# Loading x and the gap's pieces in parts of two rows, released by different steps of a strip

**Profiler page.** One profiled execution on the slowest core, in us unless ns is written; L12 is line 12 of the kernel. 1 busy time (PEld: TensorE's weight loads), 2 busy tenths in 40 slices (PEclk: granted clock), 3 DMA queues, 4 the chain that ended last, 5 costly groups with the idle time before them and its releaser, 6 DMA issues. The chain is left out here.

```text
span 4766.3 us, 226415 instructions
## 1 busy us (share of the span) xinstructions
PE 4007.7 (84%) x99554; PEld 2499.5 (52%) x99554; DVE 3250.6 (68%) x12790; ACT 2926.5 (61%) x4823; POOL 2773.3 (58%) x1847
## 2 busy tenths in 40 slices
PE   0789888888888888888888888889988899356998
PEld 0455555555555555545555555555555555136766
DVE  0587777777777777767777777777777787126333
ACT  4576666676666766757667676666666666002443
POOL 2476766676666767766677776677776777100000
PEclk9999999999998999989999999899999999666999
DMA  9222222222222222222222222222121221773999
GB/s 286 99 94 92 90 78 92 94 94 87 78 93 93 94 94 91 95 73 94 94 91 95 87 88 85 93 59 58 59 59 59 59 59 48 223 256 116 340 340 336
DMA packets 288669, 549.52 MB, mean 115 GB/s; under 512 B 17552, under 2 KB 231856, under 8 KB 273008
## 3 DMA queue, kind: packets, MB, share of 16 engines
q1 hardware_dynamic: 285648, 521.93, 33.1%
q10 hardware_dynamic: 288, 13.11, 1.3%
q0 software_dynamic: 1792, 0.52, 0.2%
HBM read 358.27 MB, written 176.16 MB: 112 GB/s over the span
## 5 line engine op out<-in xcount | busy, mean ns | idle before, releaser
L706 DVE SCALAR_TENSOR_TENSOR act_h<-bank,rstd,ffn_b 128x64 f32<-128x64 f32 x4096 | 808.8, 275 | 587.9 <-PE bank L772 587.3
L492 POOL TENSOR_TENSOR rstd<-vare,minus_half 128x16 f32<-128x16 f32 x256 | 744.3, 2908 | 766.8 <-DVE vare L697 766.8
L772 PE MATMUL bank<-xt,conv_w 64*32 64x512 f32 (+1 forms) x18432 | 1079.0, 602 | 19.1 <-issue 17.9
L506 POOL TENSOR_TENSOR act_f<-act_h 128x1024 f32<-128x1024 f32 x256 | 599.5, 2364 | 423.5 <-ACT act_h L603 423.5
L772 PEld LDWEIGHTS bank<-xt,conv_w 64*32 64x32 f32 x18432 | 436.7, 107 | 557.9 <-issue 526.5
L585 ACT ACTIVATE hid<-bank,conv_b 128x512 f32<-128x512 f32 x256 | 161.9, 684 | 781.6 <-PE bank L772 781.6
L684 DVE BATCH_NORM_STATS2 stats<-x1t 128x6 f32<-128x64 f32 x4096 | 543.0, 211 | 97.9 <-ACT x1t L598 94.2
L506 POOL TENSOR_TENSOR x1f<-x1t 128x1024 f32<-128x1024 f32 x256 | 600.2, 2365 | 0.0
L772 PE MATMUL bank<-xw,g 64*64 64x64 f32 x16384 | 358.2, 235 | 245.4 <-issue 230.4
L496 POOL TENSOR_TENSOR prob<-prob,rden 128x512 f32<-128x512 f32 x512 | 517.4, 1038 | 17.6 <-DVE rden L677 17.6
L772 PEld LDWEIGHTS bank<-xw,g 64*64 64x64 f32 x16384 | 312.8, 147 | 409.0 <-issue 408.6
(11 more groups left out here) (144 smaller groups left out, 6816.7 us busy)
## 6 DMA issues: line engine op xcount, KB each, us to landing
xt<-in_x SPq DMA_DIRECT2D x240, 640.0 KB, 5.0
out<-stage SPq DMA_DIRECT2D x256, 512.0 KB, 8.0
xg<-in_x SPq DMA_DIRECT2D x96, 1024.0 KB, 8.4
mode_columns<-zs SPq DMA_DIRECT2D x512, 80.0 KB
work<-mode_columns SPq DMA_DIRECT2D x40, 1024.0 KB, 10.8
xs<-in_x SPq DMA_DIRECT2D x8, 4096.0 KB, 18.4
w<-in_w ACTq DMA_DIRECT2D x2, 6400.0 KB, 54.4
xt<-in_x SPq DMA_DIRECT2D x8, 1152.0 KB, 5.4
```

The source lines that it names most:

```text
L492: pool.tensor_tensor(rstd[:, q], vare[:, q], minus_half[:], ALU.pow).then_inc(rstd_ok[q], 1)
L506: pool.tensor_tensor(dst[:, k], src[:, 0], src[:, 1], op).then_inc(done[k], 1)
L706: last = v.scalar_tensor_tensor(out=act_h[:, q, h, a * C:a * C + C], in0=bank[B_F[q][a]][:, h * C:h * C + C], scalar=rstd[:, q, h, a:a + 1 ...
L772: return p.matmul(o, l, r, start=start, stop=stop, skip_group_check=True)
```

**Starting point.**

- median of three runs: 4733.54 us (4722.65 to 4733.78)
- the profiled execution: 4768.47 us, span 4766.3 us
- busy: PE, PEld, DVE, ACT, POOL: 84%, 52%, 68%, 61%, 58% of the span
- mean granted TensorE clock: 0.933
- moved by DMA: 549.52 MB, mean 115 GB/s
- x load, issue to landing: 5.0 us for 640 KB (x240)
- gap's piece, issue to landing: 8.4 us for 1024 KB (x96)

**Reference program.**

```python
q, k, v = conv1x1(x, qk_w, qk_b), ..., conv1x1(x, v_w, v_b)     # windows of 8x8 pixels
ow = softmax(q @ k.T * SCALE) @ v
gap = x.mean(axis=(2, 3))                                       # over the whole image
gate = sigmoid(relu(gap @ se1_w.T + se1_b) @ se2_w.T + se2_b)
attn_out = conv1x1(from_windows(ow), out_w, out_b) * gate
ms = conv1x1(relu(conv3x3(x, ms1_w) + ms1_b), ms2_w, ms2_b)
x1 = x + attn_out + ms
h = gelu(layernorm_over_channels(x1) @ fc1_w.T + fc1_b)
x = x1 + h @ fc2_w.T + fc2_b
# layer 1
x_ht = dht_2d(x)[:, :, :20, :20]
y = gaussian_smoothing_4d(dht_2d(compl_mul2d(x_ht, w1)) / (H * W)) * mask
```

**Patch.** x comes in five parts of two rows and the gap's piece in four parts of two rows. The parts of x for strip s+1 are issued after `x1_ok[1]` of the strip before, `s_ps[0]`, `s_ps[1]`, `v_ps[1]` of the current strip and `f_ps[0]` of the strip before (a step that TensorE does within the current one). The store follows them. The gap's parts for strip s+1 are then issued already in strip s, after `sum_ok`, `c_ps`, `p_ps[0]` and `a_ps[0]`. The counts that the readers wait for follow the number of parts (`IN`, `n1 * 64`).

```diff
-        IN = 2 * 16
+        PIECES_X = 5
+        IN = 16 * PIECES_X
...
-            def load(pair, s, par):
+            def load(pair, s, par, piece):
+                r0 = s * WS - 1
+                low, high = 2 * piece, 2 * piece + 2
...
+                sp.dma_start(xt[par][:, low:high, :], x_pair[pair, :, r0 + low:r0 + high, :]).then_inc(x_in[par], 16)
+
+            def gap_piece(pair, s, piece):
+                rows = slice(2 * piece, 2 * piece + 2)
+                sp.dma_start(xg[:].rearrange("c (h w) -> c h w", h=WS)[:, rows, :],
+                             x_pair[pair, :, s * WS + 2 * piece:s * WS + 2 * piece + 2, :]).then_inc(xg_in, 16)
...
             def strip(n1, par, s, following, since=2, until=2):
...
+                if since >= 1:
+                    sp.wait_ge(x1_ok[1], c1)
                 if until >= 2:
...
+                    load(pair, at, 1 - par, 0)
+                if following is not None and s == 0:
                     if since >= 1:
                         sp.wait_ge(sum_ok, c1)
-                    gap_piece(following, s)
+                    for piece in range(4):
+                        gap_piece(following, 0, piece)
+                if until >= 2:
+                    sp.wait_ge(s_ps[0], c0)
+                    load(pair, at, 1 - par, 1)
+                    sp.wait_ge(s_ps[1], c0)
+                    load(pair, at, 1 - par, 2)
+                    sp.wait_ge(v_ps[1], c0)
+                    load(pair, at, 1 - par, 3)
+                    if since >= 1:
+                        sp.wait_ge(f_ps[0], c1)
+                    load(pair, at, 1 - par, 4)
                 if since >= 2:
                     store(c2)
+                if following is not None and s < STRIPS - 1:
+                    sp.wait_ge(sum_ok, c0)
+                    gap_piece(following, s + 1, 0)
+                    sp.wait_ge(c_ps, c0)
+                    gap_piece(following, s + 1, 1)
+                    sp.wait_ge(p_ps[0], c0)
+                    gap_piece(following, s + 1, 2)
+                    sp.wait_ge(a_ps[0], c0)
+                    gap_piece(following, s + 1, 3)
```

More of the change, by code:

```diff
@@ L430, in _ @@
             sp.wait_ge(zero_row, 1)
-            def load(pair, s, par):
-                if s == 0:
+            def load(pair, s, par, piece):
+                r0 = s * WS - 1
+                low, high = 2 * piece, 2 * piece + 2
+                if s == 0 and piece == 0:
                     sp.dma_start(xt[par][:, 0, :], zrow[:]).then_inc(x_in[par], 16)
-                    sp.dma_start(xt[par][:, 1:ROWS, :], x_pair[pair, :, 0:ROWS - 1, :]).then_inc(x_in[par], 16)
-                elif s == STRIPS - 1:
-                    sp.dma_start(xt[par][:, 0:ROWS - 1, :], x_pair[pair, :, H - ROWS + 1:H, :]).then_inc(x_in[par], 16)
-                    sp.dma_start(xt[par][:, ROWS - 1, :], zrow[:]).then_inc(x_in[par], 16)
[L439 to L447, removed]
+                    return
+                if s == 0 and piece == 1:
+                    low = 1
+                if s == STRIPS - 1 and piece == PIECES_X - 2:
+                    high = ROWS - 1
+                if s == STRIPS - 1 and piece == PIECES_X - 1:
+                    sp.dma_start(xt[par][:, ROWS - 1, :], zrow[:]).then_inc(x_in[par], 16)
+                    return
+                sp.dma_start(xt[par][:, low:high, :], x_pair[pair, :, r0 + low:r0 + high, :]).then_inc(x_in[par], 16)
[3 more added lines that the diff above has]
+                             x_pair[pair, :, s * WS + 2 * piece:s * WS + 2 * piece + 2, :]).then_inc(xg_in, 16)
             def store(c2):
@@ L459, in strip @@
             def strip(n1, par, s, following, since=2, until=2):
-                c2, c1, _, _ = counts(sp, n1)
-                if until >= 2:
[L462 to L469, removed]
@@ L470, in strip @@
-                if following is not None:
+                c2, c1, c0, _ = counts(sp, n1)
+                if s == STRIPS - 1:
+                    pair = following
+                elif following is None:
+                    pair = PAIRS - 1
+                else:
+                    pair = following - 1 if isinstance(following, int) else sp.snap(following - 1)
+                at = (s + 1) % STRIPS
+                if since >= 1:
+                    sp.wait_ge(x1_ok[1], c1)
+                if until >= 2:
+                    load(pair, at, 1 - par, 0)
@@ L483, in drain @@
                 sp.wait_ge(z_out, 64 * (ALL + 1))
-            load(0, 0, 0)
+            for piece in range(PIECES_X):
+                load(0, 0, 0, piece)
             all_strips(sp, strip, turn, drain)
@@ L577, in gap_sum @@
             def gap_sum(s, n1):
-                sc.wait_ge(xg_in, sc.snap(n1 * 16) if not isinstance(n1, int) else n1 * 16)
+                sc.wait_ge(xg_in, sc.snap(n1 * 64) if not isinstance(n1, int) else n1 * 64)
                 column = sums[:, s:s + 1] if isinstance(s, int) else sums[:, bass.ds(s, 1)]
```

**Estimate beforehand.** TensorE, busy 84% of the span, was taken as the bound, short of instructions where loads run. Savings of 2.5 us in 96 strips and 1.2 us in 32, 240 + 38 = 278 us, gave 4455 us, range 4340 to 4610.

**Effect.** The kernel now needs 5.8% less time.

The changed kernel takes 4458.26 us, median of four runs (4437.28 to 4459.82), against 4729.86 us for the kernel before on the same chip: a ratio of 0.9417, 95% interval 0.9386 to 0.9448, 272 us less. The profiled executions are further apart, 4459.82 and 4768.47 us, 309 us, because that of before is some 35 us above its own timed runs; sums made from rows therefore come out somewhat high.

A forecast was written before the change was run, and what follows sets the result against it.

The forecast's parts named there:

- The main cause: In the strips, TensorE's holes put down to "issue", one of 1.87 us, are instruction fetches queueing behind bursts of loads.
- A fetch waits behind one part: With nine parts of about 260 KB over the strip, each burst is near 1 us and delays a fetch by one part.
- Idle time and clock, the two terms of a strip: A strip loses about 2.7 to 3.5 us of TensorE idle time and about 1 us to the low clock.
- The last image pair: Its 32 strips, which load no gap pieces, were to save 1.2 us each, 38 us together.
- The step that took the last pair's pace as the price of the gap's traffic: Without gap pieces a thousand matmuls take 40.3 against 42.6 us, so the gap's traffic alone costs 1.7 us a strip.
- The strongest way to slower: Each part stalls the fetch 0.8 us, five in quiet stretches; less 2.8 saved, 1.2 us in 96 strips, 4850 us; slower 0.08.
- the 2.5 us of the sum: The saving taken for each of the 96 strips outside the last image pair, 240 us together.
- The last part of x, released late: Released by f_ps[0] at about 2028.2 us, landing in about 5 us; GpSimd copies about 7 us after, so covered.

**Why the prediction was right.**

The forecast was 4455 us (4340 to 4610), faster, and the measured time is 4458.26 us. The mechanism held; one of its steps and some terms of the sum did not, and that the total came out within 4 us is partly luck.

- **The main cause: bursts of loads kept the next block of instructions from TensorE, and the change makes no long burst.** The prediction read holes of up to 3.4 us put down to "issue", in the middle of a run of matmuls and only behind the loads, as a fetch of instructions queueing behind them. The counts bear that out: before and after the change the holes stand whole multiples of about 253 counted instructions apart, and TensorE does 251 of them for each 16.4 KB packet of the instruction queue. The trace shows the fetch itself: its packet takes 1.0 us and TensorE goes on 1.4 us after its end, with and without the change. Before, the packet starts 0.2 us into the holes over 2 us (median, 1.2 us in the latest tenth); after, it starts 1.1 us ahead of the holes of 1 to 2 us. Over the same 69,000 matmuls there are 78 holes over 2 us before and 6 after. That the loads are what delays it is shown by taking them away: the kernel before with its loads of x and the gap cut to 32 KB each took 4471.73 us, ratio 0.9394 (0.9365 to 0.9422): as fast as the changed kernel (0.9417), 6.1 and 5.8% below before. Writes into SBUF getting in TensorE's way would not keep to a count of instructions.
- **"A fetch waits behind one part": wrong in what remains.** The holes didn't go: 1.1 to 1.65 us are left at the boundary in the densest run of small matmuls. They are as long with hardly any loads (1.09 to 1.41 us, and at the same matmul), so it isn't a part of x that the fetch waits for. It isn't the stores: with hardly any loads, 90 of 170 holes had an idle data queue around the fetch, and they are no shorter (1.3 against 1.0 us). What is left is that 256 instructions of small matmuls are used up sooner than the next block comes.
- **Idle time and clock, the two terms of a strip.** The prediction saw 2.7 to 3.5 us of idle time and about 1 us of slow clock in a strip, and took 2.5 us off in the 96 strips with a gap's piece. The 3.5 us stand where a pair's last strip is loaded, one of 32, whose x comes in one transfer. From 1100 to 2100 us the saving is 3.7 us per thousand matmuls, at 732 a strip 2.7 us: 1.45 us of idle time and 1.26 us by the clock. Over all strips with a gap's piece (150:3200 before, 150:2700 after) it is 42.1 less 38.5, 2.7 us again. The timed runs are 35 us closer together than the profiled ones and make it 2.2 us ((272 - 60)/96). So the total was about right, with less from the holes and more from the clock.
- **The last image pair was mis-sized.** 1.2 us a strip were taken off; it went from 700/17.497 = 40.0 to 700/18.699 = 37.4 us per thousand matmuls, 1.9 us a strip, 60 us instead of 38. With 96 x 2.7 the rows give some 320 us, near the profiled spans' 308; the timed runs give 272, since the profiled execution of before was 35 us slower than the timed ones.
- **The step that took the last pair's pace as the price of the gap's traffic overstated it.** It gave 1.7 us a strip. With the gap's whole piece moved onto the convolution and nothing else changed, the kernel took 4648.7 us against 4767.04, 2.3% less: 1.2 us a strip. The x halves left in the old place still opened holes of 3.2 us. The two bursts cost nearly their own shares: x spread alone took 3.2% off, the gap's piece spread alone 2.1%, and both 5.8%.
- **The strongest way to slower** was that each part stalls the fetch where it falls, 0.8 us in five places that had been quiet. In 400 us of the kernel after one hole over 0.5 us was found outside the dense run and the convolution's first matmuls, 0.51 us in the attention's matmuls, and the same matmuls have one with hardly any loads too (0.96 us). The convolution takes in a whole MB without a hole. The price itself, 4.0 us of stalls less 2.8 saved, used another saving than the 2.5 us of the sum.
- **The last part of x, released late, stays covered,** as forecast. In 320 us of the kernel after GpSimd waited only for VectorE's variance and ScalarE's gelu, never for a load. A part doesn't land in near 1 us, though: it takes 2.9 us from its issue.
- **Cutting alone was worth more than the prediction would have given it.** All nine parts issued at the old places, with no spreading in time, took 4641.18 us, 2.6% below before. Its cause is not shown: pieces of 2 KB inside one transfer of the gap brought nothing (ratio 0.9999), which leaves the slower issue of nine transfers, 5 us against 1.6 to 1.9, and the thinner bursts that come of it.

**What to carry to other kernels.**

When TensorE stands still in the middle of like matmuls and the profile names only "issue", count its instructions between the holes: if the counts are multiples of one number near 256, it waits for instructions, and the transfers queued at that time are the first thing to spread or to move onto steps that use few instructions in a microsecond, such as matmuls of 512 columns. Where the trace keeps the packets of the instruction queue, look when they start: one that starts inside the hole points at the loads, as before the change, and one that starts ahead of it and is still too late points at steps that are too dense, as after it. Take all the bursts off the dense steps; here each one that was left kept about its own share of the loss, 2.6 to 3.7 of 5.8%. A run with the loads cut to slivers tells how much there is to be had; here the change had taken it all, and what is left is in the number of instructions of the dense steps.

**What the runs showed of the hardware that was not expected.**

- A hole at a boundary of instruction blocks costs twice. The x1f/act_f column matmuls that follow a 3.38 us hole take 1.07 us each, where they take 0.60 to 0.62 us in other strips: they run at 1.2 GHz, half of the 2.4 GHz level, for some 4 us (granted clock 0.61 in 2052:2056). After the 1.1 to 1.65 us holes of the changed kernel the granted clock stayed at 1.00. By the clock alone the change saved 1.7 of 3.7 us per thousand matmuls. The Trainium skill, TensorE: Matmul & The Clock Gate, Part 1: The HAM clock gate, says that a gate sets the clock by how busy the PE has been; the trace agrees: 0.61 behind the long hole, 1.00 behind the short ones.
- A fetch of instructions takes 1.0 us for its packet of 16.4 KB and another 1.4 us until TensorE goes on, in every kernel here. Five runs of 64 small matmuls with their weight loads, with 16 column matmuls between the second and the third, outrun it with only 0.09 of the DMA engines' time in use: 1.1 to 1.6 us at one boundary of six in most strips.
- The Trainium skill, DMA: Bandwidth & Descriptors, Queues, rings and completion order, has each engine take turns between queues packet by packet. The trace neither shows nor refutes the turns. It shows that a fetch's packet is no longer behind a burst than without one (1.0 us), and that it starts later, so that holes of 3.1 to 3.9 us come about; what it waits for ahead of its start isn't recorded.
